# Rounding the last weight matrix of a ternary feed-forward block on three engines: GpSimd two units, VectorE five, ScalarE nine

## The chip, the cores and the metric

One Trainium2 chip, all eight of its cores. Each core runs the same program on its own share and none talks to another. The time is that of the slowest core, in device microseconds. A core has TensorE (PE, matmuls), VectorE (DVE), ScalarE (ACT), GpSimd (POOL) and SyncE (SP, which issues nearly all transfers). They run their own instruction streams and meet at semaphores.

## The reference

A block of three parts on `x` (4 sequences of 128 tokens, 1024 features), each behind a layer norm and added to `x`: cross attention over a cache of 2048 tokens, a linear attention with decay, and a feed-forward block. Only the last one's third product is touched by the change:

```python
def activation_quant(x, num_bits=8):
    s = qp / jnp.clip(jnp.max(jnp.abs(xf), axis=-1, keepdims=True), EPS, None)
    return (jnp.clip(jnp.round(xf * s), qn, qp) / s).astype(x.dtype)

def weight_quant(w):
    s = 1.0 / jnp.clip(jnp.mean(jnp.abs(wf)), EPS, None)
    return (jnp.clip(jnp.round(wf * s), -1.0, 1.0) / s).astype(w.dtype)

h = jax.nn.silu(bit_linear(x, w_gate)) * bit_linear(x, w_up)
h = rms_norm(h, ln_weight)
return bit_linear(h, w_down)      # 4096 -> 1024
```

Every weight matrix of this block (4 million numbers) is divided by its mean absolute value, rounded and clamped to -1, 0 or 1. The mean is over the whole matrix, so nothing of a matrix can be rounded until all of it has been read.

## The kernel before

**Shares.** Two cores have one sequence between them. Each computes the attention's keys and values for all 128 tokens and the rest for its own 64.

**Weights of the feed-forward block.** Each of the three matrices comes in sixteen units of 128x2048 f32 (1 MB): `raw[0..15]` gate, `raw[16..31]` up, `raw[32..47]` down (`DOWN` = 32). For each unit three things are done. Its absolute values are summed (`sum_abs`, by ScalarE or VectorE). When all sixteen sums of a matrix are there, the mean and its reciprocal `wscale` are made and the semaphore `scales` counts up. Then the unit is *rounded*: f32 times `wscale` into int16, `w16[r]`, which lies in the same bytes as `raw[r]`. At last it is *clamped* by VectorE to bf16 (fp8 for the first two matrices), `tern[r]`, in the same bytes again. The clamp is always VectorE's (L634), one per unit in the order 0 to 15; the rounding is ScalarE's (L443) or VectorE's (L630, and L616 for one unit that it rounds ahead of time).

**Who rounds.** `ROUNDED_ON_DVE` lists, for each of the three matrices, the units that VectorE rounds; `rounds_on_act(r)` is true for all others. For the last matrix it is 0, 3, 5, 8, 10 and 13, so ScalarE has 1, 2, 4, 6, 7, 9, 11, 12, 14 and 15. Ahead of the clamp of a unit rounded by ScalarE, VectorE waits on `round_act`; behind a rounding of its own it waits for its own result (`link`).

**The tail.** All units of the last matrix have landed and been summed when the last mean is made. What follows, by engine:

- VectorE finishes the hidden values `hw` (64 tokens of 4096, laid out as 128x2048), adds its sum of squares, rounds unit 0 (L616, `round_ahead`), takes the inverse norm from GpSimd, makes the scale of the activations (L855 to L857), rounds columns 512 to 1023 and 1536 to 2047 of `hw` to `hq16` (L861, two instructions), clamps all four quarters to `hqb` (L868), clamps units 0 and 1, copies half of the transposed activations out of PSUM (L871), and clamps unit 2. Then come the clamps of 3 to 15, with its own roundings between them. The last instruction (L877) scales the product and adds it to `xd`.
- ScalarE rounds units 1 and 2, waits for the scale, rounds the other two quarters of `hw` (L570), copies its half of the transposes (L572) and rounds its remaining eight units.
- TensorE transposes `hqb` (L1097, sixteen of 128x128), waits for both copies, and multiplies unit by unit, four matmuls each (L1107), waiting on `ternary` for each unit's clamp.
- GpSimd makes the five inverse norms of the kernel: for each a TENSOR_SCALAR on one element a partition (L410) and a TENSOR_TENSOR with the power -0.5 (L412). The fifth is that of the hidden values. It does nothing else but a few memsets at the start.

VectorE, ScalarE and GpSimd each run their instructions in program order. The line that rounds on ScalarE is

```python
nc.scalar.activation(w16[r], raw[r][:].rearrange("p (h c) -> p h c", h=2), ACT.Copy, scale=wscale[:, m:m + 1]).then_inc(round_act, 1)
```

Of the kernel before, what the change touches and what calls it, by code (L numbers as in the profile page):

```python
# [8 lines left out]
ALU = mybir.AluOpType  # L9
# [57 lines left out]
NG = 16  # L67
GATE, UP, DOWN = 0, NG, 2 * NG
# [20 lines left out]
          "tokens": DOWN + 11, "products": DOWN + 10, "gated": (DOWN + 12, DOWN + 14, DOWN + 14, NF),  # L89
          "hidden": (DOWN + 13, DOWN + 13, NF, NF)}  # L90

ROUNDED_ON_DVE = ((2, 6, 10, 14), (0, 4, 7, 8, 12), (0, 3, 5, 8, 10, 13))
SUMMED_ON_DVE = ((5, 8, 12, 15), (), (1, 3, 4, 7, 9, 12, 15))
MEAN_BLOCK = 2
MEAN_CHUNK = 1
# [15 lines left out]


def rounds_on_act(r):
    return r % NG not in ROUNDED_ON_DVE[r // NG]


def sums_on_act(f):
# [3 lines left out]
def build(nc, x_in, mask, ctx, wx, bqk, bv, wl, wf, lnw_in, rmsw, rot_in, decay, ident_in, swap_in, out):  # L121
    es = ExitStack()
    with es:
        base = (nc.sbuf_base + 31) // 32 * 32

        def at(name, kib, shape, dt):
            return nc.alloc_sbuf_tensor_at(name, shape, dt, offset=base + int(kib * KIB))
# [5 lines left out]
        def f_room(f):  # L133
            m, n = divmod(f, NG)
            if m == 1 and n < FIRST_UP:
                return (188, 196, 144, 152)[n]
            if m < 2:
                return 8 * n
            return 8 * (n + FIRST_UP) if n < OVER_UP else (128, 136, 0, 8)[n - OVER_UP]

        raw = [at(f"ffn_raw{f}", f_room(f), [P, 2048], F32) for f in range(NF)]
        w16 = [at(f"w16_{f}", f_room(f), [P, 2, 2048], I16)[:, :, 0:1024] for f in range(NF)]
# [43 lines left out]
        def small(name, shape, dt=F32):  # L186
            n = int(np.prod(shape[1:])) * (2 if dt in (BF16, I16) else 4)
            t = at(name, at_small[0] / KIB, shape, dt)
            at_small[0] += (n + 31) // 32 * 32
            return t  # L190
# [20 lines left out]
        wscale = small("wscale", [P, 3])  # L211
# [14 lines left out]
        def sem(name):  # L226
            return es.enter_context(nc.semaphore(name))
# [75 lines left out]
        tot_ready = sem("tot_ready")  # L303
        scales = sem("scales")
        round_act = sem("round_act")
        ternary = sem("ternary")
        scg_ready = sem("scg_ready")
        silu_done = sem("silu_done")
# [16 lines left out]
        def acts_upto(r):  # L325
            return sum(rounds_on_act(n) for n in range(r + 1))
# [66 lines left out]
        @block.gpsimd  # L393
        def _(pool):
            nc.gpsimd.memset(ones[:], 1.0).then_inc(consts_made, 1)
            nc.gpsimd.memset(mhalf[:], -0.5).then_inc(pchain, 1)
            pool.wait_ge(pchain, 1)
            for n, (v, scale, eps) in enumerate([(mv[:, 1:2], 1.0, 1e-5), (mv[:, 1:2], 1.0, 1e-5),
                                                 (ssum[:], 1.0 / E, 1e-5), (mv[:, 1:2], 1.0, 1e-5),
                                                 (hsum[:], 1.0 / I, 1e-6)]):  # L400
                if n == 2:

                    pool.wait_ge(ssum_ready, 1)
                else:

                    pool.wait_ge(var_ready, n + 1 if n < 2 else n)
                if n:

                    pool.wait_ge(rstd_ready, n)
                nc.gpsimd.tensor_scalar(vpe[:], v, scale, eps, ALU.mult, ALU.add).then_inc(pchain, 1)  # L410
                pool.wait_ge(pchain, n + 2)
                nc.gpsimd.tensor_tensor(rstd[:, n:n + 1], vpe[:], mhalf[:], ALU.pow).then_inc(rstd_ready, 1)  # L412

        @block.scalar
        def _(act):
# [161 lines left out]
        def _(dve):  # L577
# [3 lines left out]
            def link(ins):  # L581

                count[0] += 1
                ins.then_inc(chain, 1)
                dve.wait_ge(chain, count[0])
# [26 lines left out]
            def round_ahead(n):  # L612

                r = DOWN + n
                dve.wait_ge(scales, 3)
                link(nc.vector.tensor_scalar(w16[r], raw[r][:].rearrange("p (h c) -> p h c", h=2), wscale[:, 2:3], 1.0, ALU.mult, ALU.min))  # L616
                ahead.append(r)

            def make_ternary(upto):
                for r in range(done["round"], upto):  # L620
                    m, n = divmod(r, NG)
                    scale = wscale[:, m:m + 1]
                    clamp = {"saturate": False} if r < DOWN else {}
                    if n == 0:

                        dve.wait_ge(scales, m + 1)
                    if rounds_on_act(r):
                        dve.wait_ge(round_act, acts_upto(r))
                    elif r not in ahead:
                        link(nc.vector.tensor_scalar(w16[r], raw[r][:].rearrange("p (h c) -> p h c", h=2), scale, 1.0, ALU.mult, ALU.min))  # L630
                    if n and r < DOWN:

                        dve.wait_ge(ternary, r - n + n // 4 + 1)
                    nc.vector.tensor_scalar(tern[r][:, :, :], w16[r], -1.0, 1.0, ALU.max, ALU.min, **clamp).then_inc(ternary, 1)  # L634
                done["round"] = max(done["round"], upto)
# [149 lines left out]
            for j in range(2, 4):  # L785
                for h in range(2):
                    c = 4 * h + j
# [64 lines left out]
            link(nc.vector.tensor_tensor(amax[:, 1:2], hst[:, 1:2], ps[:, 1, 1:2], ALU.max))  # L852
            round_ahead(ROUNDED_ON_DVE[2][0])
            dve.wait_ge(rstd_ready, 5)
# [337 lines left out]
```

## Time and profile before

| | |
|---|---|
| median of 3 runs | 340.98 us (339.48 to 342.51) |
| the profiled execution | 337.56 us |
| its slowest core, first to last instruction | 335.5 us (core 7) |
| its fastest core | 325.0 us (core 4) |
| TensorE busy | 260.1 us, 78% of the span |
| VectorE busy | 156.2 us, 47% |
| ScalarE busy | 170.1 us, 51% |
| GpSimd busy | 7.9 us, 2% |
| HBM read | 90.48 MB |

The busy times are over the whole span; the transfers of the weights end some 30 us before its end, and the stretch behind them has a limit of its own. A row's time is from the start of an instruction to its end; where a row stands for several instructions of one kind (x3), from the first start to the last end. In brackets stands how long the engine had been idle before it and what ended the wait. The granted clock of TensorE is given as a share of 2.4 GHz.

### The profile page before, as it was taken

How to read it: one execution, taken by the hardware profiler on the slowest of the kernel's cores; microseconds unless marked ns; L12 is line 12 of the kernel's file. 1: busy time of each engine (PE TensorE's matmuls, PEld its weight loads, DVE VectorE, ACT ScalarE, POOL GpSimd, SP SyncE). 2: the span in 40 equal slices, each digit the busy share in tenths (PEclk: the TensorE clock that was granted, in tenths of full speed). 3: DMA queues.
4: the chain of work that ended last, by engine and by line, in shares of the span. 5: the costliest groups of instructions: out<-in, count | busy, mean ns of one | idle time of the engine just before them, and what ended most of it. 6: DMA issues, size and time to landing. Idle time of an engine off the chain costs nothing.

```text
span 335.5 us, 2393 instructions; the slowest of 8 cores (325.0 to 335.5 us)
## 1 busy us (share of the span) xinstructions
PE 260.1 (78%) x838; PEld 120.4 (36%) x838; DVE 156.2 (47%) x212; ACT 170.1 (51%) x178; POOL 7.9 (2%) x16
## 2 busy tenths in 40 slices
PE   0897895999967999998939873679866187994673
PEld 0644443544443446543324320134452022442320
DVE  2202011163201756777940003038769823678994
ACT  1202073171514356946008995329797205968793
POOL 1000000000000000000000000000003000001000
PEclk9999986788866888888866868679856665686567
DMA  7978999999999845699998999996999999970001
GB/s 204 318 231 226 350 343 327 286 355 347 297 335 294 305 124 198 214 322 334 329 324 295 320 342 332 347 336 225 251 290 332 345 347 346 341 295 0 0 0 31
DMA packets 19051, 90.89 MB, mean 271 GB/s; under 512 B 2392, under 2 KB 2776, under 8 KB 12896
## 3 DMA queue, kind: packets, MB, share of 16 engines
q1 hardware_dynamic: 18880, 90.20, 82.3%
q10 hardware_dynamic: 160, 0.56, 0.4%
q8 instruction: 6, 0.10, 0.1%
q14 instruction: 5, 0.04, 0.1%
HBM read 90.48 MB, written 0.26 MB: 270 GB/s over the span
## 4 chain that ended last, share of the span: by engine, by line
PE 59%; DMA 25%; DVE 10%; issue 2%; ACT 1%; POOLq 0%; POOL 0%; SPq 0%; ACTq 0%; DVEq 0%
PE ps L895 20%; DMA ring<-wl 14%; DMA ring<-ctx 10%; PE ps L937 10%; PE ps L959 9%; PE ps L915 5%; PE ps L1079 5%; PE ps L904 4%; DVE tern L634 3%; DVE w L630 2%; PE ps L1060 2%; PE ps L1029 1%; PE ps L884 1%; PE ps L1107 1%; ACT junk L432 1%
## 5 line engine op out<-in xcount | busy, mean ns | idle before, releaser
L895 PE MATMUL ps<-ring,xT 128*128 128x512 f32 x160 | 85.1, 692 | 5.4 <-DMA ring<-wl 5.3
L432 ACT ACTIVATE junk<-ffn_raw 128x2048 fp8e4<-128x2048 f32 x37 | 70.7, 1910 | 33.5 <-DMA ffn_raw<-wf 31.9
L443 ACT ACTIVATE w<-ffn_raw,wscale 128x2048 int16<-128x2048 f32 x33 | 63.6, 1996 | 1.7 <-DVE wscale L608 1.6
L895 PEld LDWEIGHTS ps<-ring,xT 128*128 128x128 f32 x160 | 34.4, 220 | 52.5 <-issue 43.0
L634 DVE TENSOR_SCALAR tern<-w 128x2048 fp8e4<-128x2048 int16 (+1 forms) x48 | 48.5, 1045 | 4.7 <-ACT w L443 4.0
L959 PE MATMUL ps<-ring,pT 128*128 128x512 f32 x60 | 37.6, 767 | 1.5 <-DVE pT L708 1.5
L915 PE MATMUL ps<-ident,ring 128*128 128x128 f32 x120 | 20.8, 331 | 19.9 <-DMA ring<-ctx 17.8
L937 PE MATMUL ps<-keysT,qT 128*128 128x512 f32 x64 | 33.2, 680 | 0.9 <-DVE keysT L663 0.9
L455 ACT COPY keysT<-ps 128x512 f32<-128x512 f32 x15 | 8.8, 586 | 41.1 <-PE ps L915 41.1
L915 PEld LDWEIGHTS ps<-ident,ring 128*128 128x128 f32 x120 | 17.3, 170 | 28.0 <-issue 14.5
L663 DVE COPY keysT<-ps 128x512 f32<-128x512 f32 x15 | 10.3, 690 | 33.6 <-PE ps L915 33.5
L591 DVE TENSOR_REDUCE absacc<-ffn_raw 128x1 f32<-128x2048 f32 x11 | 24.8, 2279 | 1.1 <-DMA ffn_raw<-wf 1.0
L937 PEld LDWEIGHTS ps<-keysT,qT 128*128 128x128 f32 x64 | 13.8, 217 | 19.4 <-issue 19.4
L904 PE MATMUL ps<-ring,oT 128*64 128x512 f32 x32 | 12.5, 953 | 9.7 <-DMA ring<-wl 9.0
L1079 PE MATMUL ps<-tern,xqT 128*64 128x512 fp8e4 x128 | 18.5, 464 | 0.7 <-ACT xqT L548 0.7
L904 PE MATMUL ps<-ring,xT 128*64 128x512 f32 x32 | 12.3, 900 | 8.4 <-DMA ring<-wl 8.4
L959 PEld LDWEIGHTS ps<-ring,pT 128*128 128x128 f32 x60 | 13.4, 245 | 13.4 <-issue 11.6
L630 DVE TENSOR_SCALAR w<-ffn_raw,wscale 128x2048 int16<-128x2048 f32 x14 | 17.9, 1280 | 0.0
L1107 PE MATMUL ps<-tern,hqT 128*64 128x512 bf16 x64 | 12.7, 543 | 4.1 <-DVE tern L634 3.3
L750 DVE TENSOR_TENSOR rot<-ps,rot 128x1024 f32<-128x1024 f32 (+1 forms) x2 | 1.9, 950 | 25.8 <-PE ps L895 25.8
L1079 PEld LDWEIGHTS ps<-tern,xqT 128*64 128x64 bf16 x128 | 8.5, 132 | 10.4 <-issue 2.2
L482 ACT ACTIVATE sc<-sc,negmax 128x512 f32<-128x512 f32 x4 | 2.9, 718 | 17.6 <-DVE negmax L693 17.6
(140 smaller groups left out, 164.7 us busy)
## 6 DMA issues: line engine op xcount, KB each, us to landing
ffn_raw<-wf SPq DMA_DIRECT2D x48, 1024.0 KB, 14.3
ring<-wl SPq DMA_DIRECT2D x32, 512.0 KB, 9.1
ring<-wx SPq DMA_DIRECT2D x24, 512.0 KB, 9.6
ring<-ctx SPq DMA_DIRECT2D x15, 512.0 KB, 8.4
sc<-mask SPq DMA_DIRECT2D x4, 256.0 KB, 10.5
x<-x_in SPq DMA_DIRECT2D x1, 512.0 KB, 3.7
vnew<-bv SPq DMA_DIRECT2D x1, 512.0 KB, 4.7
asb<-decay ACTq DMA_DIRECT2D x1, 512.0 KB, 6.4
```

The source lines that it names most:

```text
L432: nc.scalar.activation(junk[:], raw[f][:], ACT.Abs, accum_out=absacc[:, f:f + 1], saturate=False).then_inc(abs_act, 1)
L443: nc.scalar.activation(w16[r], raw[r][:].rearrange("p (h c) -> p h c", h=2), ACT.Copy, scale=wscale[:, m:m + 1]).then_inc(round_act, 1)
L591: nc.vector.tensor_reduce(absacc[:, f:f + 1], raw[f][:], AX.X, ALU.add, apply_absolute_value=True).then_inc(abs_dve, 1)
L630: link(nc.vector.tensor_scalar(w16[r], raw[r][:].rearrange("p (h c) -> p h c", h=2), scale, 1.0, ALU.mult, ALU.min))
L634: nc.vector.tensor_scalar(tern[r][:, :, :], w16[r], -1.0, 1.0, ALU.max, ALU.min, **clamp).then_inc(ternary, 1)
L895: ins = nc.tensor.matmul(ps[:, b + h, :], lhs[:, c, :], ring[SLOT[units[c]]][:, 512 * h:512 * h + 512], start=(c == 0), stop=(c == EB - 1))
L904: ins = nc.tensor.matmul(ps[OWN * h:OWN * h + OWN, b, :], lhs[:, c, 0:OWN], ring[SLOT[units[c]]][:, 512 * h:512 * h + 512], start=(c == 0) ...
L915: ins = nc.tensor.transpose(ps[:, b + c // 4, (c % 4) * P:(c % 4 + 1) * P], src[:, c * P:(c + 1) * P], ident[:])
L937: ins = nc.tensor.matmul(ps[:, 6, :], qT[:, c, :], keysT[:, c, :], start=(c == 0), stop=(c == EB - 1))
L959: ins = nc.tensor.matmul(ps[:, 2 + h, :], pT[:, c, :], values[:, 512 * h:512 * h + 512], start=(c == 0), stop=(c == BT - 1))
L1079: ins = nc.tensor.matmul(ps[OWN * t:OWN * t + OWN, b + ic, :], xqT[:, c, :], tern[f][:, c % 2, 512 * t:512 * t + 512], start=(c == 0), sto ...
L1107: ins = nc.tensor.matmul(ps[OWN * h:OWN * h + OWN, 2, :], hqT[:, j, OWN * t:OWN * t + OWN], tern[f][:, ib % 2, 512 * h:512 * h + 512], sta ...
```

## The change

GpSimd rounds units 7 and 14 of the last matrix (`ROUNDED_ON_POOL`), with one TENSOR_SCALAR of 128x2048, f32 to int16, for each, behind its fifth inverse norm and a wait for the third count of `scales`. VectorE's list becomes 0, 3, 5, 9 and 11, and ScalarE has the nine others. Ahead of the clamps of 7 and 14 VectorE waits on a new semaphore, `round_pool`. Clamps, matmuls, transfers and all work on the first two matrices stay as they were.

```diff
--- before.py
+++ after.py
@@ -89,7 +89,8 @@
           "tokens": DOWN + 11, "products": DOWN + 10, "gated": (DOWN + 12, DOWN + 14, DOWN + 14, NF),
           "hidden": (DOWN + 13, DOWN + 13, NF, NF)}
 
-ROUNDED_ON_DVE = ((2, 6, 10, 14), (0, 4, 7, 8, 12), (0, 3, 5, 8, 10, 13))
+ROUNDED_ON_DVE = ((2, 6, 10, 14), (0, 4, 7, 8, 12), (0, 3, 5, 9, 11))
+ROUNDED_ON_POOL = (DOWN + 7, DOWN + 14)
 SUMMED_ON_DVE = ((5, 8, 12, 15), (), (1, 3, 4, 7, 9, 12, 15))
 MEAN_BLOCK = 2
 MEAN_CHUNK = 1
@@ -111,7 +112,7 @@
 
 
 def rounds_on_act(r):
-    return r % NG not in ROUNDED_ON_DVE[r // NG]
+    return r % NG not in ROUNDED_ON_DVE[r // NG] and r not in ROUNDED_ON_POOL
 
 
 def sums_on_act(f):
@@ -303,6 +304,7 @@
         tot_ready = sem("tot_ready")
         scales = sem("scales")
         round_act = sem("round_act")
+        round_pool = sem("round_pool")
         ternary = sem("ternary")
         scg_ready = sem("scg_ready")
         silu_done = sem("silu_done")
@@ -410,6 +412,9 @@
                 nc.gpsimd.tensor_scalar(vpe[:], v, scale, eps, ALU.mult, ALU.add).then_inc(pchain, 1)
                 pool.wait_ge(pchain, n + 2)
                 nc.gpsimd.tensor_tensor(rstd[:, n:n + 1], vpe[:], mhalf[:], ALU.pow).then_inc(rstd_ready, 1)
+            pool.wait_ge(scales, 3)
+            for r in ROUNDED_ON_POOL:
+                nc.gpsimd.tensor_scalar(w16[r], raw[r][:].rearrange("p (h c) -> p h c", h=2), wscale[:, 2:3], 1.0, ALU.mult, ALU.min).then_inc(round_pool, 1)
 
         @block.scalar
         def _(act):
@@ -624,7 +629,9 @@
                     if n == 0:
 
                         dve.wait_ge(scales, m + 1)
-                    if rounds_on_act(r):
+                    if r in ROUNDED_ON_POOL:
+                        dve.wait_ge(round_pool, ROUNDED_ON_POOL.index(r) + 1)
+                    elif rounds_on_act(r):
                         dve.wait_ge(round_act, acts_upto(r))
                     elif r not in ahead:
                         link(nc.vector.tensor_scalar(w16[r], raw[r][:].rearrange("p (h c) -> p h c", h=2), scale, 1.0, ALU.mult, ALU.min))
```

The order of instructions on VectorE, in the second half of the tail, before. In the names, unit 8 is 40, unit 9 is 41 and so on up to unit 15, which is 47; `w16_40 <- ffn_raw40` is a rounding, `tern40 <- w16_40` a clamp. The rows run from the clamp of unit 7 to that of unit 15.

```order
L634 TENSOR_SCALAR tern39_184<-w16_39_136 128x2x1024
L630 TENSOR_SCALAR w16_40_137<-ffn_raw40_89,wscale_251 128x2x1024
L634 TENSOR_SCALAR tern40_185<-w16_40_137 128x2x1024
L634 TENSOR_SCALAR tern41_186<-w16_41_138 128x2x1024
L630 TENSOR_SCALAR w16_42_139<-ffn_raw42_91,wscale_251 128x2x1024
L634 TENSOR_SCALAR tern42_187<-w16_42_139 128x2x1024
L634 TENSOR_SCALAR tern43_188<-w16_43_140 128x2x1024
L634 TENSOR_SCALAR tern44_189<-w16_44_141 128x2x1024
L630 TENSOR_SCALAR w16_45_142<-ffn_raw45_94,wscale_251 128x2x1024
L634 TENSOR_SCALAR tern45_190<-w16_45_142 128x2x1024
L634 TENSOR_SCALAR tern46_191<-w16_46_143 128x2x1024
L634 TENSOR_SCALAR tern47_192<-w16_47_144 128x2x1024
```

The same place after:

```order
L641 TENSOR_SCALAR tern39_184<-w16_39_136 128x2x1024
L641 TENSOR_SCALAR tern40_185<-w16_40_137 128x2x1024
L637 TENSOR_SCALAR w16_41_138<-ffn_raw41_90,wscale_251 128x2x1024
L641 TENSOR_SCALAR tern41_186<-w16_41_138 128x2x1024
L641 TENSOR_SCALAR tern42_187<-w16_42_139 128x2x1024
L637 TENSOR_SCALAR w16_43_140<-ffn_raw43_92,wscale_251 128x2x1024
L641 TENSOR_SCALAR tern43_188<-w16_43_140 128x2x1024
L641 TENSOR_SCALAR tern44_189<-w16_44_141 128x2x1024
L641 TENSOR_SCALAR tern45_190<-w16_45_142 128x2x1024
L641 TENSOR_SCALAR tern46_191<-w16_46_143 128x2x1024
L641 TENSOR_SCALAR tern47_192<-w16_47_144 128x2x1024
```

VectorE's roundings of units 8, 10 and 13 are gone and those of 9 and 11 are new, one less in all. Behind its last rounding stand five clamps, where there were three.

ScalarE, behind its last wait (the copy of the transposed activations), before:

```order
L572 COPY hqT_231<-ps 128x1024
L443 ACTIVATE w16_36_133<-ffn_raw36_85,wscale_251 128x2x1024
L443 ACTIVATE w16_38_135<-ffn_raw38_87,wscale_251 128x2x1024
L443 ACTIVATE w16_39_136<-ffn_raw39_88,wscale_251 128x2x1024
L443 ACTIVATE w16_41_138<-ffn_raw41_90,wscale_251 128x2x1024
L443 ACTIVATE w16_43_140<-ffn_raw43_92,wscale_251 128x2x1024
L443 ACTIVATE w16_44_141<-ffn_raw44_93,wscale_251 128x2x1024
L443 ACTIVATE w16_46_143<-ffn_raw46_95,wscale_251 128x2x1024
L443 ACTIVATE w16_47_144<-ffn_raw47_96,wscale_251 128x2x1024
```

and after:

```order
L577 COPY hqT_231<-ps 128x1024
L448 ACTIVATE w16_36_133<-ffn_raw36_85,wscale_251 128x2x1024
L448 ACTIVATE w16_38_135<-ffn_raw38_87,wscale_251 128x2x1024
L448 ACTIVATE w16_40_137<-ffn_raw40_89,wscale_251 128x2x1024
L448 ACTIVATE w16_42_139<-ffn_raw42_91,wscale_251 128x2x1024
L448 ACTIVATE w16_44_141<-ffn_raw44_93,wscale_251 128x2x1024
L448 ACTIVATE w16_45_142<-ffn_raw45_94,wscale_251 128x2x1024
L448 ACTIVATE w16_47_144<-ffn_raw47_96,wscale_251 128x2x1024
```

Eight roundings became seven: units 7, 9, 11 and 14 are gone, 8, 10 and 13 have come.

GpSimd's last rows before, the end of the third and the fourth and fifth inverse norm:

```order
L412 TENSOR_TENSOR rstd_241<-scalars_257 128x1
L410 TENSOR_SCALAR scalars_257<-mv_240 128x1
L412 TENSOR_TENSOR rstd_241<-scalars_257 128x1
L410 TENSOR_SCALAR scalars_257<-scalars_257 128x1
L412 TENSOR_TENSOR rstd_241<-scalars_257 128x1
```

and after, from the end of the fourth on:

```order
L414 TENSOR_TENSOR rstd_241<-scalars_257 128x1
L412 TENSOR_SCALAR scalars_257<-scalars_257 128x1
L414 TENSOR_TENSOR rstd_241<-scalars_257 128x1
L417 TENSOR_SCALAR w16_39_136<-ffn_raw39_88,wscale_251 128x2x1024
L417 TENSOR_SCALAR w16_46_143<-ffn_raw46_95,wscale_251 128x2x1024
```

The two roundings are the last things on its queue, and nothing on GpSimd stands behind them.

## Rows read from the trace of the kernel before

**Rows 1.** Spans of the cores: us, mean granted TensorE clock; the slowest.

```profile
core 7: 335.5 us, clock 0.763
```

**Rows 2.** Chain that ended last, in time: start us, us, engine, tile, line.

```profile
309.08 1.49 POOLq L123
...
312.64 1.90 PE ps L1097 x16
...
329.39 2.00 PE ps L1107 x12
```

**Rows 3.** VectorE's timeline: start us, us, engine, line, operation, out<-in, count.

```profile
308.86 1.29 DVE L616 TENSOR_SCALAR w<-ffn_raw,wscale 128x2048 int16<-128x2048 f32 x1
...
311.30 0.88 DVE L861 TENSOR_SCALAR hq<-hw,scalars 128x512 int16<-128x512 f32 x2
...
313.07 1.29 DVE L634 TENSOR_SCALAR tern<-w 128x2048 bf16<-128x2048 int16 x2
...
315.41 0.69 DVE L634 TENSOR_SCALAR tern<-w 128x2048 bf16<-128x2048 int16 x1
316.02 1.28 DVE L630 TENSOR_SCALAR w<-ffn_raw,wscale 128x2048 int16<-128x2048 f32 x1
317.34 1.29 DVE L634 TENSOR_SCALAR tern<-w 128x2048 bf16<-128x2048 int16 x2
...
319.86 1.90 DVE L634 TENSOR_SCALAR tern<-w 128x2048 bf16<-128x2048 int16 x3
321.68 1.28 DVE L630 TENSOR_SCALAR w<-ffn_raw,wscale 128x2048 int16<-128x2048 f32 x1
...
328.64 1.96 DVE L634 TENSOR_SCALAR tern<-w 128x2048 bf16<-128x2048 int16 x3
```

**Rows 4.** VectorE's instructions by line, 315.4 to 331.4: busy us, mean ns, idle before.

```profile
L634 DVE TENSOR_SCALAR tern<-w 128x2048 bf16<-128x2048 int16 x14 | 9.0, 690 | 0.2
L630 DVE TENSOR_SCALAR w<-ffn_raw,wscale 128x2048 int16<-128x2048 f32 x5 | 6.4, 1280 | 0.0
```

**Rows 5.** ScalarE's timeline, the tail.

```profile
311.30 1.33 ACT L570 ACTIVATE hq<-hw,scalars 128x512 int16<-128x512 f32 x2 [0.66 <-DVE scalars L857]
...
314.62 15.26 ACT L443 ACTIVATE w<-ffn_raw,wscale 128x2048 int16<-128x2048 f32 x8
```

**Rows 6.** TensorE's timeline, the tail.

```profile
320.61 2.77 PE L1107 MATMUL ps<-tern,hqT 128*64 128x512 bf16 x12 [0.61 <-DVE tern L634]
...
329.39 1.98 PE L1107 MATMUL ps<-tern,hqT 128*64 128x512 bf16 x12 [1.20 <-DVE tern L634]
```

**Rows 7.** Windows: us, busy of PE, PEld, DVE, ACT, POOL, PEclk, DMA, GB/s.

```profile
320.00:323.40 3.40, 2.78 (x13) 0.86 (x12) 3.37 (x5) 3.40 (x3) 0.00 (x0) 0.50 0.00 0
...
326.00:331.40 5.40, 3.90 (x24) 0.89 (x24) 4.56 (x7) 3.87 (x3) 0.00 (x0) 0.81 0.00 0
```

**Rows 8.** GpSimd's timeline, whole span.

```profile
170.40 0.19 POOL L410 TENSOR_SCALAR scalars<-mv 128x1 f32<-128x1 f32 x1 [163.41 <-DVE mv L641]
170.68 0.56 POOL L412 TENSOR_TENSOR rstd<-scalars 128x1 f32<-128x1 f32 x1
252.35 1.10 POOL L410 TENSOR_SCALAR scalars<-scalars 128x1 f32<-128x1 f32 x1 [81.11 <-DVE scalars L793]
253.53 2.24 POOL L412 TENSOR_TENSOR rstd<-scalars 128x1 f32<-128x1 f32 x1
...
309.12 1.44 POOL L412 TENSOR_TENSOR rstd<-scalars 128x1 f32<-128x1 f32 x1
```

**Rows 9.** GpSimd's instructions by line and shape: busy us, mean ns, idle before.

```profile
L395 POOL MEMSET ones<- 128x128 f32 x1 | 0.2, 204 | 0.3 <-POOLq L1186 0.3
...
L396 POOL MEMSET scalars<- 128x1 f32 x1 | 0.1, 98 | 0.0
```

**Rows 10.** VectorE's timeline around GpSimd's third power.

```profile
252.18 2.36 DVE L634 TENSOR_SCALAR tern<-w 128x2048 fp8e4<-128x2048 int16 x2
254.44 1.28 DVE L630 TENSOR_SCALAR w<-ffn_raw,wscale 128x2048 int16<-128x2048 f32 x1
```

## The prediction

> **What bounds the kernel now.** I read the spans of the cores first: core 7 is the slowest, 335.5 us [rows 1], and the profiled execution took 337.56 us, so 2.1 us lie around the span. Everything below is core 7. Then the chain of waits, from 306 us to the end, because nothing ahead of that point changes. It shows one unbroken chain with no transfer in it: GpSimd's queue with its power until 310.57, then VectorE's roundings of the activations, TensorE's transposes at 312.64, and at last twelve matmuls from 329.39 [rows 2]. Between 315.41 and 328.64 the chain is VectorE alone.
>
> VectorE's timeline says why [rows 3]. From 315.41 to 330.60 (328.64 + 1.96) it never stops: fourteen clamps L634 and five roundings L630, with 0.2 us idle before them in all [rows 4]. A clamp inside a run comes every 0.61 us (1.90 us for three, the next piece starting 1.82 us after the run did); a rounding takes 1.32 us from its start to that of the clamp behind it (316.02 to 317.34). 14 x 0.61 + 5 x 1.32 gives 15.1 us, and 15.19 are there. ScalarE is just as full: eight roundings in 15.26 us, 1.91 each, ending at 329.88 [rows 5], one clamp before the end. TensorE waits for clamps and ends at 331.37, 0.77 us after the last one [rows 6]. So both rounding engines bound the tail, with VectorE a hair behind, and taking work off one alone would give almost nothing.
>
> **What the change removes.** Ahead of 315.41 nothing moves on VectorE or ScalarE: units 0, 1 and 2 are rounded by the same engines. Behind it VectorE has four roundings in place of five, ScalarE seven in place of eight. VectorE's stretch is 15.19 - 1.32 = 13.87 us, to 329.28. ScalarE's last is ready 1.91 us earlier, at 327.97, and VectorE comes to clamp 15 only at 328.62 (315.41, thirteen clamps at 0.61, four roundings at 1.32), so no clamp waits for ScalarE (I walked through all; this margin of 0.6 us is the smallest). Behind VectorE's last rounding there are now five clamps, 11 to 15, not three. They come every 0.61 us, while TensorE takes 0.66 us for a unit (1.98 us for the last twelve matmuls, four to a unit [rows 6]). Clamp 11 is through at 315.41 + 10 x 0.61 + 4 x 1.32 + 0.08 = 326.87, plus 5 x 0.66 is 330.2 against 331.37: the reshuffle alone brings **-1.2 us**. This needs the clock: the granted clock was 0.50 (1.2 GHz) from 320.0 to 323.4, when twelve matmuls took 2.77 us, 0.92 a unit, and 0.81 from 326 on [rows 6, 7]. At 0.92 a unit TensorE would end at 331.5 and the gain would be 0. I take -1.2, as the work that feeds the clock comes in the same order as before; 0 is the other end.
>
> **What the change adds: two GpSimd roundings of 128x2048, f32 to int16.** They stand behind the fifth power on its queue, and their semaphore (scales) has long been counted by then, so the first starts when the power ends: 309.12 + 1.44 = 310.56, with issue 310.6 [rows 2, 8]. The trace has no GpSimd instruction of this size. From below: a memset of 128 elements takes 204 ns and of one element 98 [rows 9], 0.83 ns an element, so 2048 make 1.71, and with the 0.19 us of a one-element TENSOR_SCALAR [rows 8] 1.9 us. From above: if what an element read costs adds to what an element written costs, twice 1.71 and 0.19, 3.6 us. A two-step operation with a conversion is neither a memset nor plainly the double; I take the middle, D = 2.75 us. The Trainium skill (GPSIMD Engine Reference, section 4.1 Engine selection) calls one-input operations roughly line-rate; by that the price would be the lower bound, and no row shows it. The same page (section 3.1) measures a two-input add over 2048 fp32 at 4.50 us; with that as D the sum below would be +7.1 us, 348.1 us.
>
> As to their own lateness: even at 310.6 + 2 x 3.6 plus some waiting the second is done before 320 us, VectorE comes to clamp 7 at 321.10 (315.41, five clamps, two roundings) and to clamp 14 at 328.0. GpSimd is never waited for by semaphore.
>
> **What they disturb.** GpSimd's power has five executions. At 170.68 it took 0.56 us, with no VectorE clamp or rounding near. At 309.12 it took 1.44: VectorE's rounding had run since 308.86 and ended at 310.15, and the power ended 0.41 us later [rows 3, 8]. At 252.35 the one-element TENSOR_SCALAR took 1.10 us and not 0.19: it ended at 253.45, and the first of two clamps that began at 252.18 ended about there (2.36 us for both, the second started after about 1.14). The power behind it ran to 255.77, and VectorE's rounding ended at 255.72 [rows 8, 10]. So a GpSimd instruction that touches SBUF waits until VectorE's fast clamp or rounding is through, and it gets in where one such instruction ends and the next begins, though VectorE's queue was full. That is a resource handed over at the ends of instructions. Whether VectorE waits as completely for GpSimd no row shows, as GpSimd had only one-element instructions. The delay to VectorE lies between 0 and the full length of a GpSimd rounding; I take the full length, since the one direction that can be seen is exclusive and gives VectorE no right of way. The Trainium skill states this rule (SBUF — State Buffer, section Who interferes with whom): one pair of ports is an exclusive lock for a whole instruction, whoever starts first has it and the other blocks. In the one direction the trace agrees (1.44 us for 0.56); the other is not in it.
>
> Then the place is the worst in the tail. At 310.6 GpSimd starts; VectorE has three one-element instructions until 311.27, which I let pass. At 311.30 comes the first activation rounding L861, needed by the transposes, and it waits until 310.6 + D. Delay D - 0.7 = 2.05 us. (Were the one-element ones blocked too, D - 0.1.) When GpSimd's first ends, VectorE has its turn with L861, and GpSimd's second gets in at its end, by the pattern at 253.3: the next L861 waits for another D = 2.75 us. ScalarE has its own two roundings of the activations done by 312.63 [rows 5] and then waits for the transposes, as does TensorE, so nothing works ahead behind this delay: clamps 0 and 1, the only ones with slack, are not on this stretch, and every clamp, transpose and ScalarE rounding behind moves by the whole 4.8 us.
>
> **Sum.** 2.05 + 2.75 - 1.2 = +3.6 us: 337.56 becomes 341.2 for an execution like the profiled one. The profiled one is 3.4 us under the median of the runs, 340.98, and on that scale the forecast is **344.6 us**, +1.06%. The kernel's own runs span 339.48 to 342.51, so about 1% is what can be told from no change.
>
> **The rivals.**
> 1. *The second GpSimd rounding finds cover.* VectorE keeps its queue going through L861, L868 and clamps 0 and 1; GpSimd comes in at 314.36, where clamp 1 ends and VectorE waits for transposes, copies from PSUM and does a one-element instruction until 315.41 [rows 3]: 1.05 us of it are hidden. Then (D - 0.7) + (D - 1.05) - 1.2: +0.85 us at D = 1.9, +2.55 at 2.75; about 342.5 us. Against it speaks 253.45, where GpSimd got in between two clamps.
> 2. *Not slower: VectorE isn't held up at all*, because the waiting is one-sided. Then GpSimd waits, as at 253.53, with at least 3 us of slack before unit 7, and what is left is -1.2 us: 339.8 us. It decides from the point where one GpSimd rounding delays VectorE by less than 0.9 us (two less the hidden 0.7 against 1.2). For it: no row shows VectorE late beside GpSimd. Against it: nothing in GpSimd's rows [rows 8] gives VectorE precedence.
> 3. *GpSimd is slower than the double of its memset*, D above 3.6 us: 2D - 1.9, from +5.3 us, 346.3 us and up. For it: its power on one element costs 0.56 us where memset costs 0.10, so what it computes per element may count.
> That GpSimd becomes the bound by its semaphore I leave out, for the slack above.
>
> **How the numbers follow.** The forecast (full waiting, D 1.9 to 3.6, that is +1.9 to +5.3 us, 342.9 to 346.3) gets 0.50; rival 1 0.22; rival 2 0.16; rival 3 0.12. The range from 339.5 (rival 2 with a little scatter) to 347.5 (into rival 3) leaves out less than 2 in 10. Slower by over 1% means above 344.4: a little over half of the forecast's chance and all of rival 3, 0.41. Faster by over 1% would need rival 2 and a lucky measurement, 0.04. Within 1%: 0.55.
>
> **What the changed profile would show.** Right: GpSimd has two TENSOR_SCALAR rows of 2.75 us or so from about 310.6 on; VectorE's L861 pair (now L868) takes not 0.88 but about 5 us with idle or stretched time in it; the stretch from clamp 2 to the last clamp is 13.9 us, without waits for ScalarE or GpSimd; TensorE's last piece has twenty matmuls. Rival 1: one long gap at L868 and one around the copy of hqT. Rival 2: L868 still takes 0.88 us, and GpSimd's rows are long. Rival 3: rows above 3.6 us. The prediction is wrong if VectorE's L868 is undisturbed, if the stretch behind hqT is not shorter, or if TensorE's clock stays at 1.2 GHz to the end.

## The result and the profile after

| | before | after |
|---|---|---|
| median | 340.23 us (4 runs, 338.95 to 342.51) | 353.02 us (4 runs, 352.11 to 353.49) |
| ratio | | 1.0352, 95% interval 1.0291 to 1.0413 |
| the profiled execution | 337.56 us | 352.68 us |
| slowest core | core 7, 335.5 us | core 3, 350.9 us |
| GpSimd busy, whole span | 7.9 us | 22.4 us |

The kernel became 12.8 us slower, where +3.6 was forecast and 347.5 was the top of the range. Here and below a ratio compares only executions in which neither die ran slow, a median takes all of them.

Cores reach the tail at different times (on the eight of before from 297.3 to 308.6 us), so I compare a stretch that begins and ends alike on every core: from VectorE's sum of squares (L851 before, L858 after) to the end of its last instruction (L877, L884). I call it *the tail*. Its medians over the eight cores, from VectorE's timelines, in us:

| kernel | sum to L868 | L868 pair | L868 to clamp 2 | clamp 2 to last clamp | wait for TensorE | tail |
|---|---|---|---|---|---|---|
| before (L861) | 2.70 | 0.88 | 3.24 | 15.19 | 0.73 | 23.48 |
| after | 6.56 | 10.11 | 3.22 | 13.81 | 0.72 | 35.17 |

(L868 is VectorE's rounding of the activations. The columns but the last two differ by at most 0.01 us between cores. Each column is a median of its own.) The tail grew by 11.7 us: the first two columns grew by 13.09 us, and 1.39 came back in the fourth. The kernel's interval is +9.9 to +14.1 us, and 11.7 lies in it. The 12.8 us of the medians also hold how late the cores reach the tail, which scatters between executions: the slowest core is there at 308.6 us before, at 312.4 after, and at 312.7 in the run below that leaves GpSimd's roundings out.

VectorE's timeline after, core 3 (start us, us, engine, line, operation, tiles, shapes, count; in brackets the idle time before it):

```profile
312.63 1.29 DVE L621 TENSOR_SCALAR w<-ffn_raw,wscale 128x2048 int16<-128x2048 f32 x1
314.43 0.21 DVE L862 TENSOR_SCALAR amax<-amax,rstd 128x1 f32<-128x1 f32 x1 [0.52 <-POOL rstd L414]
314.68 0.16 DVE L863 RECIPROCAL s<-amax 128x1 f32<-128x1 f32 x1
314.88 4.02 DVE L864 SCALAR_TENSOR_TENSOR scalars<-s,rstd 128x1 f32<-128x1 f32 x1
318.94 10.11 DVE L868 TENSOR_SCALAR hq<-hw,scalars 128x512 int16<-128x512 f32 x2
328.96 0.88 DVE L875 TENSOR_SCALAR hqb<-hq 128x512 bf16<-128x512 int16 x4
...
332.27 0.69 DVE L641 TENSOR_SCALAR tern<-w 128x2048 bf16<-128x2048 int16 x1
...
342.97 3.10 DVE L641 TENSOR_SCALAR tern<-w 128x2048 bf16<-128x2048 int16 x5
346.79 0.75 DVE L884 SCALAR_TENSOR_TENSOR xd<-ps,scalars,xd 128x512 f32<-128x512 f32 x1 [0.72 <-PE ps L1114]
```

The rows answer to [rows 3]. The last product of the scale, L864, takes 4.02 us with one element a partition; the reciprocal ahead of it took 0.16. The pair L868 takes 10.11 us where [rows 3] have 0.88. No idle time is shown in the pair: here a VectorE instruction that is held up counts as running. Behind clamp 2 (332.27) all is as quick as before. The last clamps come as a run of five (3.10 us), as forecast.

GpSimd's timeline after, which answers to [rows 8]:

```profile
312.89 1.44 POOL L414 TENSOR_TENSOR rstd<-scalars 128x1 f32<-128x1 f32 x1
314.32 14.44 POOL L417 TENSOR_SCALAR w<-ffn_raw,wscale 128x2048 int16<-128x2048 f32 x2
```

And two lines by source (lowest, middle and highest duration in ns, first and last start):

```profile
L417 POOL TENSOR_SCALAR w<-ffn_raw,wscale x2: 7152/7222/7292, 314.3 to 321.5; 128x2048 int16<-128x2048 f32 x2
...
L868 DVE TENSOR_SCALAR hq<-hw,scalars x2: 2819/5094/7369, 318.9 to 321.7; 128x512 int16<-128x512 f32 x2
```

One GpSimd rounding takes 7.2 us. The first ran from 314.32 to about 321.5, and the first L868 (2.82 us from 318.94) ended 0.3 us behind it. The second ran to 328.76, and the second L868 (7.37 us) ended 0.3 us behind that. Who waits here is VectorE, and it waits out one whole instruction of GpSimd after the other.

ScalarE and TensorE after, answering to [rows 5, 6]:

```profile
318.94 1.33 ACT L575 ACTIVATE hq<-hw,scalars 128x512 int16<-128x512 f32 x2 [4.53 <-DVE scalars L864]
330.57 1.01 ACT L577 COPY hqT<-ps 128x1024 bf16<-128x1024 bf16 x1 [10.30 <-PE ps L1104]
331.48 13.36 ACT L448 ACTIVATE w<-ffn_raw,wscale 128x2048 int16<-128x2048 f32 x7
```

```profile
329.50 1.89 PE L1104 MATMUL ps<-identb,hqb 128*128 128x128 bf16 x16 [17.16 <-DVE hqb L875]
...
343.72 3.03 PE L1114 MATMUL ps<-tern,hqT 128*64 128x512 bf16 x20 [1.28 <-DVE tern L641]
```

ScalarE's two roundings of the activations are done at 320.27 and it then has nothing for 10.3 us. The granted clock for the last twenty matmuls of this core was 1.00 (2.4 GHz), 3.03 us for five units, 0.61 each.

### The profile page after: what moved, and what is told of

It reads as the page before. It is cut to its first block, busy times and chain, and to the rows that moved or that the text cites. A ratio compares the mean times of both kernels' runs of the same rounds, so it can differ in the third digit from the quotient of the medians.

```text
span 350.9 us, 2393 instructions; the slowest of 8 cores (339.4 to 350.9 us)
## 1 busy us (share of the span) xinstructions
PE 259.8 (74%) x838; PEld 119.8 (34%) x838; DVE 168.1 (48%) x211; ACT 168.1 (48%) x177; POOL 22.4 (6%) x18
## 4 chain that ended last, share of the span: by engine, by line
PE 54%; DMA 28%; DVE 14%; issue 2%; ACT 1%; POOLq 0%; POOL 0%; SPq 0%; ACTq 0%; DVEq 0%
PE ps L902 19%; DMA ring<-wl 15%; DMA ring<-ctx 10%; PE ps L944 9%; PE ps L966 8%; PE ps L922 5%; PE ps L911 3%; DVE hq L868 3%; DMA ffn_raw<-wf 3%; DVE tern L641 2%; PE ps L1086 2%; PE ps L1067 2%; DVE w L637 2%; PE ps L1036 1%; DVE scalars L864 1%
## 5 line engine op out<-in xcount | busy, mean ns | idle before, releaser
L448 ACT ACTIVATE w<-ffn_raw,wscale 128x2048 int16<-128x2048 f32 x32 | 61.8, 1996 | 1.9 <-DVE wscale L613 1.9
L911 PE MATMUL ps<-ring,xT 128*64 128x512 f32 x32 | 13.2, 946 | 9.6 <-DMA ring<-wl 9.6
L1086 PE MATMUL ps<-tern,xqT 128*64 128x512 fp8e4 x128 | 16.2, 421 | 0.7 <-ACT xqT L553 0.7
L637 DVE TENSOR_SCALAR w<-ffn_raw,wscale 128x2048 int16<-128x2048 f32 x13 | 16.6, 1280 | 0.0
L1104 PE MATMUL ps<-identb,hqb 128*128 128x128 bf16 x16 | 1.9, 312 | 17.2 <-DVE hqb L875 17.2
L417 POOL TENSOR_SCALAR w<-ffn_raw,wscale 128x2048 int16<-128x2048 f32 x2 | 14.4, 7222 | 0.0
```

Source lines behind the costliest of these rows:

```text
L417: nc.gpsimd.tensor_scalar(w16[r], raw[r][:].rearrange("p (h c) -> p h c", h=2), wscale[:, 2:3], 1.0, ALU.mult, ALU.min).then_inc(round_poo ...
L911: ins = nc.tensor.matmul(ps[OWN * h:OWN * h + OWN, b, :], lhs[:, c, 0:OWN], ring[SLOT[units[c]]][:, 512 * h:512 * h + 512], start=(c == 0) ...
L1086: ins = nc.tensor.matmul(ps[OWN * t:OWN * t + OWN, b + ic, :], xqT[:, c, :], tern[f][:, c % 2, 512 * t:512 * t + 512], start=(c == 0), sto ...
```

## Experiments

The tail of each kernel is measured as above. In the diffs the changed kernel stands on the minus side unless said otherwise.

### The two roundings left out

```diff
-            pool.wait_ge(scales, 3)
-            for r in ROUNDED_ON_POOL:
-                nc.gpsimd.tensor_scalar(w16[r], ..., wscale[:, 2:3], 1.0, ALU.mult, ALU.min).then_inc(round_pool, 1)
...
                     if r in ROUNDED_ON_POOL:
-                        dve.wait_ge(round_pool, ROUNDED_ON_POOL.index(r) + 1)
+                        pass
...
-                    nc.vector.tensor_scalar(tern[r][:, :, :], w16[r], -1.0, ...
+                    nc.vector.tensor_scalar(tern[r][:, :, :], raw[r][:].bitcast(I16)... if r in ROUNDED_ON_POOL else w16[r], -1.0, ...
```

> The changed kernel without GpSimd's two roundings: units 7 and 14 are never rounded, VectorE clamps their raw bytes. Everything else (VectorE's five roundings, ScalarE's nine, the order) is as changed. Theory A (the whole loss is VectorE held up by GpSimd's roundings, and the reshuffle itself gains as predicted): L868 takes 0.88 us again, the tail ends about 1.2 to 1.5 us earlier than before, so 0.996 of the time before. Theory B (the new order of roundings or the extra semaphore costs something itself): 1.005 or more.

Ratio 1.0005 (0.9968 to 1.0043). In the tail: sum to L868 2.70 us, pair 0.88, clamps 13.80. So the whole loss goes with GpSimd's roundings, and theory B is out. But the gain is smaller than the 1.2 to 1.5 us expected: the median tail is 22.75 us, 0.73 less than before. It comes in two kinds. On three cores TensorE was done 0.72 us behind the last clamp and the tail is 22.08 us (-1.4); on five it took 1.3 to 1.8 us and the tail is 22.7 to 23.1. TensorE's last piece and the window around it (us, then busy time of PE, PEld, DVE, ACT and POOL, granted clock), first core 7, then core 0:

```profile
331.01 4.04 PE L1111 MATMUL ps<-tern,hqT 128*64 128x512 bf16 x20 [1.30 <-DVE tern L638]
```

```profile
330.00:335.00 5.00, 3.99 (x20) 1.53 (x20) 3.32 (x6) 2.13 (x2) 0.00 (x0) 0.66 0.00 0
```

```profile
328.38 3.03 PE L1111 MATMUL ps<-tern,hqT 128*64 128x512 bf16 x20 [1.30 <-DVE tern L638]
```

```profile
327.00:332.00 5.00, 3.11 (x22) 0.70 (x20) 4.24 (x7) 2.50 (x2) 0.00 (x0) 1.00 0.00 0
```

Twenty matmuls in a row take 4.04 us where the granted clock averaged 0.66, a mix of 1.2 and 2.4 GHz, and 3.03 us where it was 1.00 (2.4 GHz). The clamps come at the same pace on both, 0.61 us apart. Before its last piece TensorE did the same on both: eight matmuls in 1.2 us, then 1.30 us idle. What makes the clock differ stays open. With five units behind the last rounding the end seems to depend on it more than with three: the wait was over 1 us on five cores of eight here, on three after the change and on one before it.

### One of the two

```diff
-            for r in ROUNDED_ON_POOL:
+            for r in ROUNDED_ON_POOL[:1]:
...
```

> The changed kernel with unit 7 alone on GpSimd; unit 14 is not rounded at all. Theory A (VectorE loses the whole length of each GpSimd rounding, 7.2 us, less what it had to do at one-element size): VectorE is late by about 6.6 us in the stretch of the scale and the activations' roundings, minus 1.3 from the reshuffle, about +5 us, ratio 1.015. Rival (the second rounding costs more than the first because it gets in between the two roundings of the activations): the first costs only its 4 us behind the scale and the ratio is under 1.01.

```profile
312.19 4.02 DVE L865 SCALAR_TENSOR_TENSOR scalars<-s,rstd 128x1 f32<-128x1 f32 x1
316.24 3.21 DVE L869 TENSOR_SCALAR hq<-hw,scalars 128x512 int16<-128x512 f32 x2
```

The median was 345.63 us against 339.25, but the five runs lie between 341.34 and 348.15 and give no interval, so the tail decides. Sum to L868 6.56 us, pair 3.21, tail 28.29: +4.8 us. The delay is 3.86 + 2.33 = 6.2 us; with the second unit it was 13.1. The first rounding costs 6.2, the second 6.9, close to the length of each. The rival, by which the first costs only its 4 us, is out.

### What the 7.2 us are made of

Work was added behind the end of the kernel before: sixteen GpSimd instructions one after the other, VectorE idle. Each of these prices is from one execution.

```diff
+            pool.wait_ge(y_done, 1)
+            ...
+            step(nc.gpsimd.tensor_scalar(gb, fa..., sc1, 1.0, ALU.mult, ALU.min))
+            ...
+            step(nc.gpsimd.tensor_scalar(ia[:], fa[:], 2.0, 1.0, ALU.mult, ALU.min))
+            step(nc.gpsimd.tensor_scalar(ia[:], fa[:], sc1, None, ALU.mult))
+            step(nc.gpsimd.tensor_scalar(fb[:], fa[:], sc1, 1.0, ALU.mult, ALU.min))
+            step(nc.gpsimd.tensor_scalar(fb[:], fa[:], sc1, 1.0, ALU.mult, ALU.add))
+            ...
```

> The kernel before, with work behind its end that measures prices: GpSimd alone on sixteen instructions in a row, among them the rounding of the change and variants with one operation, an immediate scale, f32 out, contiguous out, 1024 and 512 elements, a copy, a memset; then ten times the rounding of 7 us with a VectorE instruction of another kind issued into it. Theory A (7.2 us is GpSimd's own time): the rounding takes 7.2 us with VectorE idle. Theory B (VectorE's traffic stretches it): about 3 us alone. Beside it, theory A2 (one pair of ports, taken by VectorE's fast copies and by its instructions with two operands from SBUF): a TENSOR_SCALAR of 512, a clamp, a product of two SBUF tiles and a SCALAR_TENSOR_TENSOR of one element wait some 5 us; a reduction, a copy from PSUM, bn_stats and a reciprocal do not. Theory B2 (all VectorE instructions on SBUF wait): all wait but the copy from PSUM.

GpSimd's timeline there. The rows in order: a memset; the rounding of the change; the same with an immediate scale and a contiguous output; the product alone; product and minimum into f32; product and **addition** into f32; product and minimum of 512 elements; a copy with conversion to int16:

```profile
335.20 1.80 POOL L440 MEMSET fa<- 128x2048 f32 x1 [21.58 <-DVE xd L925]
...
340.84 7.16 POOL L443 TENSOR_SCALAR gb<-fa,wscale 128x2048 int16<-128x2048 f32 x1
...
355.33 7.08 POOL L445 TENSOR_SCALAR ia<-fa 128x2048 int16<-128x2048 f32 x1
362.50 5.45 POOL L446 TENSOR_SCALAR ia<-fa,wscale 128x2048 int16<-128x2048 f32 x1
368.04 7.16 POOL L447 TENSOR_SCALAR fb<-fa,wscale 128x2048 f32<-128x2048 f32 x1
375.29 1.97 POOL L448 TENSOR_SCALAR fb<-fa,wscale 128x2048 f32<-128x2048 f32 x1
...
386.69 1.99 POOL L451 TENSOR_SCALAR ia<-fa,wscale 128x512 int16<-128x512 f32 x1
...
397.86 1.89 POOL L454 CAST ia<-fa 128x2048 int16<-128x2048 f32 x1
```

Alone, on an idle core, the rounding takes the same 7.16 us, so it is GpSimd's own time and VectorE does not stretch it. Conversion and layout are not the price either: a converting copy takes 1.89 us, and product and minimum take 7.16 us into f32 as well. The price is one of the element (3.70 us for 1024 of them, 1.99 for 512), and it hangs on the operations: product and minimum take 7.16 us, product and addition 1.97. A second run of the same kind, with thirteen GpSimd instructions behind the end of the kernel before, asked which pairs are quick:

> The kernel before, with thirteen more GpSimd instructions in a row behind its end, alone on an idle chip, to see which pairs of operations are quick. Theory A (only a product with an addition or the like has a quick form, minimum and maximum have none): product and addition in the layout of the change 1.97 us; product and product, sum and product, difference and product about 2; everything with a maximum or minimum about 7.2, with one of them alone about 5.4. Theory B (one-operation forms and all pairs but the exact product-then-sum go the slow way): product and product and sum and product about 7.2 too. Two-input sum and product of 2048: between 2 and 5 us.

In order: product and addition in the layout of the change; product and product; product and maximum; sum and product; difference and product; the minimum alone:

```profile
339.30 1.97 POOL L431 TENSOR_SCALAR gb<-fa,wscale 128x2048 int16<-128x2048 f32 x1
341.37 1.97 POOL L432 TENSOR_SCALAR ia<-fa,wscale 128x2048 int16<-128x2048 f32 x1
343.43 7.16 POOL L433 TENSOR_SCALAR ia<-fa,wscale 128x2048 int16<-128x2048 f32 x1
...
357.85 1.97 POOL L435 TENSOR_SCALAR ia<-fa,wscale 128x2048 int16<-128x2048 f32 x1
359.92 7.17 POOL L436 TENSOR_SCALAR ia<-fa,wscale 128x2048 int16<-128x2048 f32 x1
...
372.72 5.36 POOL L438 TENSOR_SCALAR ia<-fa 128x2048 int16<-128x2048 f32 x1
```

Neither theory had it. Product-sum, product-product and sum-product are quick. What was tried with a minimum or a maximum is not, but difference and product is not either, and an instruction with one operation is slow whichever it is: 5.36 to 5.45 us. The two-input sum and product of f32 took 4.49 us each.

The same in the kernel, with the product alone:

```diff
-  ... wscale[:, 2:3], 1.0, ALU.mult, ALU.min).then_inc(round_pool, 1)
+  ... wscale[:, 2:3], None, ALU.mult).then_inc(round_pool, 1)
```

> The changed kernel with one operation in GpSimd's instruction (the product, without the minimum with 1). The clamp behind it takes both ends anyway. Theory A (GpSimd's price is work per element and operation): the rounding falls from 7.2 us to 3.6 us or less, and the kernel to about 1.013 or less of the time before. Theory B (the price is that of reading, converting and writing an element): the rounding stays at 7 us and the ratio at 1.035.

```profile
310.73 11.01 POOL L417 TENSOR_SCALAR w<-ffn_raw,wscale 128x2048 int16<-128x2048 f32 x2
```

Two roundings in 11.01 us, 5.5 each: between the two theories, and as measured alone. Ratio 1.0212 (1.0067 to 1.0358, from two executions), tail 31.75 us. From 7.2 to 5.5 us a rounding is 2 x 1.7 = 3.4, and the tail is 35.17 - 31.75 = 3.4 us shorter. The loss follows the length of the instruction.

### Which VectorE instructions wait

Below, *fast* is said of VectorE's one-input instructions on SBUF that take well under the time of its others: 0.44 us for a TENSOR_SCALAR of 512 f32, where a product of two tiles takes 0.67. The first of the two runs above went on: ten times the rounding of 7.16 us on GpSimd, and beside each of them VectorE's copies from PSUM and then one instruction under test, which starts 1.3 to 1.4 us into the rounding. The instructions under test, in order: TENSOR_SCALAR of 512 f32; a clamp of 512 int16; a product of two SBUF tiles; a reduction; a product with one operand in PSUM; a copy from PSUM; TENSOR_SCALAR of one element; SCALAR_TENSOR_TENSOR of one element with both tensors in SBUF:

```profile
410.60 6.12 DVE L941 TENSOR_SCALAR fd<-fc 128x512 f32<-128x512 f32 x1
...
419.03 5.91 DVE L942 TENSOR_SCALAR bb<-ib 128x512 bf16<-128x512 int16 x1
...
427.25 3.72 DVE L943 TENSOR_TENSOR fd<-fc 128x512 f32<-128x512 f32 x1
...
435.45 0.69 DVE L944 TENSOR_REDUCE kmax<-fc 128x1 f32<-128x512 f32 x1
...
443.65 0.69 DVE L945 TENSOR_TENSOR fd<-ps,fc 128x512 f32<-128x512 f32 x1
...
451.85 0.69 DVE L946 COPY fd<-ps 128x512 f32<-128x512 f32 x1
...
460.05 0.15 DVE L947 TENSOR_SCALAR rinv<-rinv 128x1 f32<-128x1 f32 x1
...
468.25 3.19 DVE L948 SCALAR_TENSOR_TENSOR rinv<-rinv,kmax 128x1 f32<-128x1 f32 x1
```

GpSimd's roundings ran from 409.28, 417.64, 425.87 and so on, 7.16 us each. The first two waited to the end of the rounding (409.28 + 7.16 = 416.44; the instruction ended at 416.72). The product of two SBUF tiles and the one-element SCALAR_TENSOR_TENSOR waited too, but were let through early: 3.72 us for 0.69, done 5.1 us after GpSimd's start, and 3.19 us for 0.16, done 4.6 us after. All others ran at their normal length, and so did a reciprocal and BN_STATS. So theory A2 holds in kind, though the two-input ones waited 3 us and not 5. The Trainium skill (SBUF — State Buffer, section Who interferes with whom) says the same of the kinds: an instruction of VectorE in a two-port mode contends with GpSimd, and so does one with two SBUF inputs when GpSimd's reads SBUF; a reduction, or one with at most one SBUF input outside those modes, does not. The eight rows agree in kind. The changed kernel shows the early release too: L864, one element and two SBUF inputs, was let through at 318.90, also 4.6 us after GpSimd's start, and the fast L868 behind it only at its end.

### The quick form in the change

```diff
-  ... wscale[:, 2:3], 1.0, ALU.mult, ALU.min).then_inc(round_pool, 1)
+  ... wscale[:, 2:3], 0.0, ALU.mult, ALU.add).then_inc(round_pool, 1)
```

> The changed kernel with GpSimd's second operation an addition of 0.0 in place of the minimum with 1; the same values come out, as the clamp takes both ends. By the forms measured alone a product with an addition takes 1.97 us, with a minimum 7.16. Theory A (VectorE loses the length of each GpSimd rounding and nothing else): 2 x 1.97 - 0.7 of delay and the reshuffle's -1.4, so the tail from hsum to the end goes from 23.5 us to about 25.3, the kernel to 1.005 of before. Theory B (a fixed cost of being interleaved on top): the tail stays above 27 us, 1.01 or more.

```profile
311.43 1.42 DVE L864 SCALAR_TENSOR_TENSOR scalars<-s,rstd 128x1 f32<-128x1 f32 x1
312.88 2.58 DVE L868 TENSOR_SCALAR hq<-hw,scalars 128x512 int16<-128x512 f32 x2
```

L864 takes 1.42 us and the pair 2.58. Sum to L868 3.96 us, clamps 13.81, tail 25.05 us on the cores with a quick end and 25.38 in the median, as theory A has it. Ratio 1.0087 (1.0044 to 1.0129): still slower, since 2.96 us of waiting buy 1.39 of reshuffle. The three lengths side by side: GpSimd's two roundings of 14.44, 11.01 and 3.93 us in all delay VectorE by 13.09, 9.67 and 2.96 us.

### Other places

The slow instruction, started behind clamp 1:

```diff
-            pool.wait_ge(scales, 3)
+            pool.wait_ge(ternary, DOWN + 2)
```

> The changed kernel with its own slow instruction (7.2 us each), but both behind the clamp of unit 1, no longer around the scale. Theory A (VectorE has no slack anywhere in the tail, so it loses the same wherever it is held up, less the 1.05 us in which it works on PSUM): tail about 34 to 35.5 us, as against 35.2. Theory B (the place ahead of the activations' roundings is what makes it dear, since ScalarE and TensorE stand idle behind it): the tail falls below 31 us.

```profile
318.54 0.69 DVE L878 COPY hqT<-ps 128x1024 bf16<-128x1024 bf16 x1 [0.20 <-PE ps L1104]
...
319.38 6.76 DVE L641 TENSOR_SCALAR tern<-w 128x2048 bf16<-128x2048 int16 x1
326.07 8.17 DVE L637 TENSOR_SCALAR w<-ffn_raw,wscale 128x2048 int16<-128x2048 f32 x1
```

Ratio 1.0394 (1.0306 to 1.0482, from two executions), tail 35.05 us against 35.17, as theory A has it. The copy from PSUM runs beside GpSimd; then clamp 2 takes 6.76 us and the rounding behind it 8.17. The delay is 26.76 - 13.81 = 12.95 us, against 13.09 around the scale: here the PSUM copy hides part of the first rounding, there the one-element instructions do, and the two are within 0.14 us of each other. So for the slow form the place I had called the worst in the tail is as good as the other.

The quick form in two chosen places, unit 7 ahead of the fifth norm and unit 14 behind clamp 1:

```diff
+                if n == 4:
+                    pool.wait_ge(scales, 3)
+                    ... tensor_scalar(w16[DOWN + 7], ..., 0.0, ALU.mult, ALU.add)
...
-            pool.wait_ge(scales, 3)
-            for r in ROUNDED_ON_POOL:
+            pool.wait_ge(ternary, DOWN + 2)
+            ... tensor_scalar(w16[DOWN + 14], ..., 0.0, ALU.mult, ALU.add)
```

> The changed kernel with product and addition, and the two roundings put where VectorE works on PSUM or on one tile: unit 7 ahead of the fifth norm, when VectorE reduces hw, and unit 14 behind the clamp of unit 1, when VectorE copies from PSUM. Theory A (only fast copies, clamps, roundings and instructions with two SBUF tiles wait): the first costs at most 0.3 us, the second 1.97 less 1.05, with the reshuffle's -1.4 the tail is about 23.3 us against 23.5, ratio 1.00. Theory B (the place makes no difference): 25.3 us as in the run before it.

```profile
317.44 1.57 DVE L645 TENSOR_SCALAR tern<-w 128x2048 bf16<-128x2048 int16 x1
```

In the tail the early one costs nothing (2.70 and 0.88 us as before), the late one 0.87 (clamps 14.68 us; the row is clamp 2, 0.69 us before), and the median tail is 22.96 us, 0.5 less than before. For the tail theory A holds: with the quick form the place matters, as the same two roundings cost 2.96 us around the scale. The kernel's ratio is 1.0032 (0.9994 to 1.0069), not to be told from 1. Half a microsecond less would be 0.9985, just under that interval, so the tail's gain isn't seen in the kernel.

The early place used for another end, against the kernel before: GpSimd rounds unit 0, so that VectorE doesn't run a fast instruction beside the fifth norm.

```diff
 # against the kernel before
...
+                if n == 4:
+                    pool.wait_ge(scales, 3)
+                    ... tensor_scalar(w16[DOWN], ..., 0.0, ALU.mult, ALU.add).then_inc(round_pool, 1)
...
-            round_ahead(ROUNDED_ON_DVE[2][0])
```

> The kernel before, but unit 0 of the last matrix is rounded by GpSimd (product and addition, 1.97 us) ahead of the fifth norm, not by VectorE behind hsum. Theory A (ports are exclusive both ways, and the power at 309.12 took 1.44 us for 0.56 because VectorE's rounding ran): with that rounding gone the power takes 0.56 us, the scale comes 0.88 us earlier and the whole tail with it, 22.6 us against 23.5, ratio 0.997. Theory B (GpSimd's rounding delays the fifth norm by as much, or VectorE's product of hw): no gain, 1.00.

GpSimd's and VectorE's timelines:

```profile
309.25 2.32 POOL L406 TENSOR_SCALAR w<-ffn_raw,wscale 128x2048 int16<-128x2048 f32 x1 [29.82 <-DVE wscale L614]
311.65 0.19 POOL L416 TENSOR_SCALAR scalars<-scalars 128x1 f32<-128x1 f32 x1
311.93 0.55 POOL L418 TENSOR_TENSOR rstd<-scalars 128x1 f32<-128x1 f32 x1
```

```profile
309.07 0.67 DVE L843 TENSOR_TENSOR hw<-hid,lnb 128x512 f32<-128x512 f32 x1
309.77 0.69 DVE L845 TENSOR_REDUCE hmax<-hw 128x1 f32<-128x512 f32 x1
...
312.58 0.21 DVE L862 TENSOR_SCALAR amax<-amax,rstd 128x1 f32<-128x1 f32 x1 [0.97 <-POOL rstd L418]
```

The power takes 0.55 us where [rows 8] have 1.44 at this place, the sum to L868 takes 1.84 us and not 2.70, and the tail 22.63, 0.85 us less than before. GpSimd's rounding takes 2.32 us, not 1.97. It began while the product of `hw` ran, which has two SBUF inputs and ended at 309.74 (309.07 + 0.67), so it most likely waited for that; the reduction behind it runs undisturbed (0.69 us). Over 12 runs of the whole kernel the ratio is 1.0005 (0.9963 to 1.0046). 0.85 us would be 0.9975, which lies in that interval, as does no change; that this version is faster is shown for the tail and not for the kernel.

## Why the prediction was wrong

- **What bounds the tail: right for VectorE.** Nothing else than the stretch around the scale and the clamps changed. That ScalarE bounds it as well stays as read from the rows: no run took work off one of the two alone.
- **What the change removes: right on VectorE, half right on TensorE.** 15.19 - 1.32 = 13.87 us was forecast for the clamps, 13.81 came, and no clamp waited for ScalarE or GpSimd. The end behind the last clamp was given 0.66 us a unit, with 0 gain if the clock stayed low. Both happened, by core: -1.4 us where five units took 3.03 us, and -0.4 where they took 4.04 us.
- **The length of a GpSimd rounding: this is the step that failed.** D = 2.75 us between 1.9 and 3.6 was the term of the sum, and it measures 7.16 us alone, 7.15 and 7.29 in the kernel. The lower bound was sound: the quick form takes 1.97 us. The upper one was not a bound. It was made of two memsets, that is of reading and writing, and left out that the operations themselves may cost GpSimd time by the element. Product and minimum do: 5.2 us above product and addition. The row that hinted at it, the power of one element at 0.56 us, was given to a rival and not to the range. The Trainium skill's line on one-input instructions (GPSIMD Engine Reference, section 4.1 Engine selection), roughly line-rate, holds here for the copy (1.89 us) and three pairs, and not for the pair that the change uses.
- **Who waits: right.** That VectorE waits as completely as GpSimd does was taken from one direction and holds for its fast instructions, and the handover came where it was put: first L868, second GpSimd rounding, second L868. That the one-element instructions pass was right for two of three; L864, with two inputs from SBUF, took 4.02 us. It changed nothing in the sum, as L868 behind it had to wait longer anyway.
- **The sum.** With D = 7.16 the same terms give 2 x 7.16 - 0.7 - 1.2 = +12.4 us, 352.6 us on the median of before; 353.02 were measured. That this comes so near is in part chance: the tail grew by 11.7. The two small terms were each a little off. VectorE was delayed by 13.09 us for 14.44 us of roundings, so 1.35 us were hidden and not 0.7 (the first L868 passed where the second GpSimd rounding began, and only 0.3 us of the pair stood behind it), and the reshuffle gave 1.39. So the terms were the right ones, and the one that failed was mis-sized by 4.4 us, twice.
- **The rivals.** The third (D above 3.6, chance 0.12) is what happened. The first, cover for the second rounding, did not: the second costs 6.9 us. (The cover itself is there: behind clamp 1 a quick rounding of 1.98 us cost 0.87.) The second, VectorE not held up, is excluded by L868. "The place is the worst in the tail" was wrong too: with both slow roundings behind clamp 1 the tail is 35.05 us.

## What to carry to other kernels

An unknown operation has no upper bound in rows of other operations: bound it by the slowest thing that its engine could do for each element, or measure it alone, which costs one run. On GpSimd the operations of a TENSOR_SCALAR decided between 1.97 and 7.16 us, and a product that needs no clamp was quickest with an addition of zero (1.97 us; the product alone took 5.45). Work given to GpSimd costs VectorE nearly its whole length where VectorE runs fast SBUF instructions, and part of it where it runs two-input ones, so it belongs beside VectorE's reductions and PSUM copies. Even there it was shown to shorten the tail here, and not the kernel.

## What was not expected of the hardware

- A TENSOR_SCALAR with one operation is slower on GpSimd (5.36 to 5.45 us for 2048 elements) than one with two that form a quick pair (1.97 us); difference and product is slow (7.17 us) though sum and product is quick.
- VectorE's two-input instructions were let through 4.6 to 5.1 us into a 7.16 us GpSimd instruction, its fast ones only at the end. With the quick form L864 passed at 312.85, at the end of the first rounding (310.87 + 1.97). Why the slow form lets go early stays open; a reading part that ends ahead of the writing would fit, but nothing measured it.
